# A two-layer gated cross-attention model on one core: one product for the half-filled chunk, and four smaller moves

**Profile.** The page is one execution under the profiler, slowest core; times in us unless marked ns, Lnnn a source line. Parts: engine busy times, 40 slices in busy tenths (PEclk is TensorE's granted clock), DMA queues, the critical chain, the costliest instruction groups (busy, mean ns, idle before and its releaser), DMA issues.

```text
span 424.3 us, 6897 instructions
## 1 busy us (share of the span) xinstructions
PE 387.4 (91%) x2258; PEld 336.1 (79%) x2258; DVE 302.2 (71%) x612; ACT 220.7 (52%) x441; POOL 174.2 (41%) x201
## 2 busy tenths in 40 slices
PE   4888989989977987969999999999999999999994
PEld 3777879979967977958788778888787888888883
DVE  5699888777755777677777676665877666666664
ACT  3577866556455653545655544445444444444431
POOL 5954332512435113247534343554353444353510
PEclk9999899989998999999999999999999999999999
DMA  5911211110000110032221211223223243323101
GB/s 132 274 45 49 50 28 31 50 44 0 2 0 10 21 20 3 4 110 76 75 76 54 72 50 63 76 74 108 70 85 100 86 133 104 103 84 111 39 0 49
DMA packets 20818, 27.16 MB, mean 64 GB/s; under 512 B 10928, under 2 KB 13616, under 8 KB 20784
## 3 DMA queue, kind: packets, MB, share of 16 engines
q1 hardware_dynamic: 20784, 26.73, 21.7%
HBM read 24.36 MB, written 1.05 MB: 60 GB/s over the span
## 4 chain that ended last, share of the span: by engine, by line
PE 48%; DVE 4%; ACT 1%; SPq 1%; issue 1%; DMA 1%; POOL 0%; DVEq 0%; ACTq 0%
PE bank L1298 14%; PE bank L1300 14%; PE bank L1299 14%; PE bank L1195 1%; SPq L461 1%; PE bank L1218 1%; PE bank L1176 1%; PE bank L1156 1%; PE bank L1385 1%; DMA kbd<-khl 1%; DVE t_t L1012 0%; DVE h_t L1018 0%; DVE t_t L999 0%; DVE hl L1023 0%; POOL wl L558 0%
## 5 line engine op out<-in xcount | busy, mean ns | idle before, releaser
L558 POOL TENSOR_TENSOR wl<-wraw,wh 128x768 fp32r<-128x768 f32 x48 | 88.8, 1850 | 105.1 <-DVE hl L1023 105.1
L1298 PE MATMUL bank<-xh,wh 128*128 128x512 f32 (+1 forms) x288 | 108.5, 377 | 2.8 <-DVE t_t L999 2.7
L1300 PE MATMUL bank<-xh,wl 128*128 128x512 f32 (+1 forms) x288 | 102.5, 356 | 0.0
L1299 PE MATMUL bank<-xl,wh 128*128 128x512 f32 (+1 forms) x288 | 102.3, 355 | 0.0
L656 ACT ACTIVATE hh<-h_t 128x512 fp32r<-128x512 f32 (+1 forms) x72 | 40.3, 560 | 98.7 <-DVE h_t L1018 81.2
L1298 PEld LDWEIGHTS bank<-xh,wh 128*128 128x128 f32 x288 | 54.9, 191 | 10.7 <-DVE t_t L999 2.2
L1023 DVE TENSOR_TENSOR hl<-h_t,hh 128x512 fp32r<-128x512 f32 (+1 forms) x72 | 43.4, 603 | 24.8 <-ACT hh L656 24.7
L1300 PEld LDWEIGHTS bank<-xh,wl 128*128 128x128 f32 x288 | 54.6, 190 | 7.9
L1299 PEld LDWEIGHTS bank<-xl,wh 128*128 128x128 f32 x288 | 55.0, 191 | 6.7
L999 DVE SCALAR_TENSOR_TENSOR t_t<-s_t,bank 128x512 f32<-128x512 f32 (+1 forms) x72 | 42.9, 595 | 23.6 <-ACT s_t L791 23.0
L1298 PE MATMUL bank<-hh,wh 128*128 128x512 f32 (+1 forms) x144 | 51.6, 359 | 8.7 <-DVE x L1034 5.3
(11 more groups left out here) (106 smaller groups left out, 571.9 us busy)
## 6 DMA issues: line engine op xcount, KB each, us to landing
wraw<-w SPq DMA_DIRECT2D x54, 384.0 KB, 3.1
kbd<-khl SPq DMA_DIRECT2D x80, 8.0 KB
out<-x SPq DMA_DIRECT2D x8, 128.0 KB, 2.5
kbd<-khl SPq DMA_DIRECT2D x40, 16.0 KB
x<-x_in SPq DMA_DIRECT2D x2, 256.0 KB, 3.7
ctx_v<-ctx_in SPq DMA_DIRECT2D x2, 256.0 KB, 6.2
x<-x_in SPq DMA_DIRECT2D x1, 512.0 KB, 5.6
ot<-sel_in SPq DMA_DIRECT2D x1, 512.0 KB, 5.2
```

Source lines behind the costliest of these rows:

```text
L558: ops.tensor_tensor(wl[:, slot, :], wraw[:, i % WRAW, :], wh[:, slot, :].bitcast(F32), ALU.subtract).then_inc(F.w_split, 1)
L1298: nc.tensor.matmul(o, wh[:, slot, w_sl], rh, start=first, stop=False, skip_group_check=reopened)
L1299: nc.tensor.matmul(o, wh[:, slot, w_sl], rl, start=False, stop=False, skip_group_check=reopened)
L1300: return nc.tensor.matmul(o, wl[:, slot, w_sl], rh, start=False, stop=stop, skip_group_check=reopened)
```

**Timings so far.**

| | us |
|---|---|
| median of 3 runs | 424.72 |
| lowest, highest | 422.61, 425.23 |
| the profiled execution, in all | 426.17 |
| its span | 424.3 |

**Computes.**

```python
x = x + tanh(g_xattn[0]) * L0_xattn(layernorm(x), ctx, ctx)    # 32 q heads, 8 kv heads
x = x + tanh(g_ffn[0])   * L0_ffn(layernorm(x), ...)           # int32 weights: (wq - 128) * scale
x = x + tanh(g_xattn[1]) * L1_xattn(layernorm(x), ctx, ctx)    # 16 heads, 4 groups, projection Wc, bc
x = x + tanh(g_ffn[1])   * L1_ffn(layernorm(x), ...)           # 32 experts, top 8, inner size 96
# L0_ffn:  down(silu(gate(x)) * up(x)), inner size 704
# L1_ffn:  sum over experts of weight[t, e] * down_e(silu(gate_e(x)) * up_e(x)), weight 0 outside the top 8
```

**Modification.**

1. **Half chunk.** The host puts the last 64 rows of up into the padding rows of the gate chunk, so that one product gives gate in partitions 0 to 63 and up in 64 to 127, both in bank `UB`. In steps 5, 11, 17 and 23 PE's `gate` returns at once, and the one product stands where up stood. Tanh, the DVE step and the multiply read from `UB`; the padding rows of the down weights are 128 so that they give zero.
2. **q of layer 1 sooner.** What stood at the end of the step before each start (first q transposes, layer norm of tile 1, `q_copy`, the second q split) stands one step earlier; only `power` of tiles 2 and 3 stays.
3. **Low weights of dense chunks on GpSimd.** ACT first makes a float copy (`w_float`, into the new `wf`) one tick before the high part, which is now a copy of it; GpSimd subtracts in the ticks in which DVE did it. The raw buffer is free after the float copy.
4. **Weighing ahead of up.** In MoE steps DVE multiplies the mask into `t_t` first and up last; `h_full` becomes `weighed`, and ACT's rounding waits for `m_done`. `spread` moves from inside `down` of the previous step to before `up` (behind it in step 24).
5. **Last sums by rows.** The down products of steps 70 and 71 are made with tokens on the output partitions. `take_out` of the last pass runs after step 69 without the gate scale; eight fp32 matmuls (`open_rows`) with `ot` as weights and the identity moving put these sums, transposed, into banks 2 and 3 before the last up; `down_rows` adds onto them, twelve matmuls of 256 columns per step; DVE then scales and adds two tiles at a time.

```diff
+def halved(s):
+    return s < MOE0 and s % F0 == F0 - 1
+def gate_bank(s):
+    return UB if halved(s) else GB
...
             def load(i):
                 if i >= WRAW:
-                    sp.wait_ge(F.w_split, i - WRAW + 1)
+                    sp.wait_ge(F.wf_ready if i - WRAW < F0 else F.w_split, i - WRAW + 1)
...
         # gpsimd, tick0
+                if n >= 4 and (n - 4) % 3 == 0 and (n - 4) // 3 < F0:
+                    w_low((n - 4) // 3)
...
         # gpsimd and scalar, after a step
+                if s + 2 in START:
+                    q_split(A[1], START[s + 2] * HT + 1)
                 if s + 1 in START:
                     t = START[s + 1] * HT
                     power(A[1], t + 2, t + 4)
-                    q_split(A[1], t + 1)
...
-                if s + 1 in START:
-                    layer_norm(A[1], START[s + 1] * HT + 1)
-                    q_copy(A[1], START[s + 1] * HT)
+                if s + 2 in START:
+                    layer_norm(A[1], START[s + 2] * HT + 1)
+                    q_copy(A[1], START[s + 2] * HT)
...
+            def w_float(i):
+                act.wait_ge(F.w_loaded[i % WRAW], 16 * (i // WRAW + 1))
+                if i >= 2:
+                    act.wait_ge(F.w_split, i - 1)
+                nc.scalar.activation(wf[:, i % 2, :], wrawi[:, i % WRAW, :], ACT.Copy, bias=-ZERO_POINT
+                                     ).then_inc(F.wf_ready, 1)
+                if 2 <= n < 2 + 3 * F0 and (n - 2) % 3 == 0:
+                    w_float((n - 2) // 3)
...
         # vector
+            def weigh(s):
+                k = s % 2
+                dve.wait_ge(F.sg_done, s + 1)
+                dve.wait_ge(R.spread_done, (pass_of(s) - QP) * QUADS + quad(s) + 1)
+                ops.tensor_tensor(t_t[:, k, :], bank[MASK][:], t_t[:, k, :], ALU.mult).then_inc(F.weighed, 1)
...
+                if halved(s):
+                    ops.scalar_tensor_tensor(h_t[0:HALF, k, 0:w], bank[UB][HALF:P, 0:w], suh[0:HALF, c:c + 1],
+                                             t_t[0:HALF, k, 0:w], ALU.mult, ALU.mult).then_inc(F.m_done, 1)
...
         # tensor, step s
+                if s == STEPS - 1:
+                    open_rows()
                 for k, n in beside(s, 0):
                     tick(k, n)
+                if s > MOE0 and (s - MOE0) % CPQ == 0:
+                    spread(s)
                 up(s)
+                if s == MOE0:
+                    spread(s)
                 if s:
-                    down(s - 1)
+                    down_rows(s - 1) if by_rows(s - 1) else down(s - 1)
                 for k, n in beside(s, 1):
                     tick(k, n)
-                if s + 1 in START:
-                    q_transposes(A[1], START[s + 1] * HT)
-            down(STEPS - 1)
-            for t in range(HT):
-                back_tile(QP + 1, t)
+                if s + 2 in START:
+                    q_transposes(A[1], START[s + 2] * HT)
+            down_rows(STEPS - 1)
...
+            def open_rows():
+                pe.wait_ge(F.ot_act, KC * QP + 2)
+                pe.wait_ge(F.ot_dve, 2)
+                pe.wait_ge(F.x_done, TT + HT)
+                for t in range(HT):
+                    for h in range(KC):
+                        nc.tensor.matmul(bank[BACK[1][t]][:, t % 2 * DM + h * P:t % 2 * DM + (h + 1) * P],
+                                         ot[:, h, t * P:(t + 1) * P], ident[:], start=(t % 2 == 0 and h == 0), stop=False,
+                                         skip_group_check=True)
```

More of the change, by code:

```diff
@@ L137, in backs, with ups, by_rows @@
     return p * QT if p < QP else TT + (p - QP) * HT
+def halved(s):
+    return s < MOE0 and s % F0 == F0 - 1
+def ups(s):
+    return sum(not halved(i) for i in range(s + 1))
+def gate_bank(s):
+    return UB if halved(s) else GB
 def width(s):
     return QTOK if s < MOE0 else BLK
+def by_rows(s):
+    return s >= STEPS - ROWS
 def quad(s):
@@ L733, in w_high @@
                 if i < F0:
-                    nc.scalar.activation(wh[:, i, :], wrawi[:, i % WRAW, :], ACT.Copy, bias=-ZERO_POINT
-                                         ).then_inc(F.wh_ready, 1)
+                    act.wait_ge(F.wf_ready, i + 1)
+                    copy(wh[:, i, :], wf[:, i % 2, :]).then_inc(F.wh_ready, 1)
                 else:
@@ L814, in take_out @@
                 else:
-                    copy(ot[:, 0, :], bank[DB[p][0]][:], tg[:, 3:4]).then_inc(F.ot_act, 1)
+                    copy(ot[:, 0, :], bank[DB[p][0]][:], tg[:, 3:4] if p == QP else 1.0).then_inc(F.ot_act, 1)
             def route_exp(h):
@@ L1011, in multiply @@
                 else:
-                    ops.tensor_tensor(t_t[:, k, :], bank[UB][:], t_t[:, k, :], ALU.mult).then_inc(F.m_done, 1)
-            def weigh(s):
-                k = s % 2
-                dve.wait_ge(F.m_done, s + 1)
-                dve.wait_ge(R.spread_done, (pass_of(s) - QP) * QUADS + quad(s) + 1)
-                ops.tensor_tensor(h_t[:, k, :], bank[MASK][:], t_t[:, k, :], ALU.mult).then_inc(F.h_full, 1)
+                    dve.wait_ge(F.weighed, s - MOE0 + 1)
+                    ops.tensor_tensor(h_t[:, k, :], bank[UB][:], t_t[:, k, :], ALU.mult).then_inc(F.m_done, 1)
             def split_h(s):
@@ L1039, in add_tile, with add_pair @@
                 dve.wait_ge(F.back_done, backs(p) + t + 1)
-                ops.tensor_tensor(x[:, tile, :], bank[BACK[p - QP][t]][:, 0:DM], x[:, tile, :], ALU.add).then_inc(F.x_done, 1)
+                ops.tensor_tensor(x[:, tile, :], bank[BACK[0][t]][:, 0:DM], x[:, tile, :], ALU.add).then_inc(F.x_done, 1)
+            def add_pair(i):
+                t0 = tiles(QP + 1)[2 * i]
+                dve.wait_ge(F.pair_done, i + 1)
+                ops.scalar_tensor_tensor(x[:, t0:t0 + 2, :], bank[BACK[1][2 * i]][:].rearrange("p (t d) -> p t d", d=DM),
+                                         tg[:, 3:4], x[:, t0:t0 + 2, :], ALU.mult, ALU.add).then_inc(F.x_done, 2)
             def route(h):
@@ L1115, in _ @@
             split_h(STEPS - 1)
-            take_out(QP + 1)
-            for t in range(HT):
-                add_tile(QP + 1, t)
+            for i in range(HT // 2):
+                add_pair(i)
         @block.tensor
@@ L1316, in gate, with projection @@
                     pe.wait_ge(F.sg_done, s)
[L1317 removed]
+                projection(s, GB, 0).then_inc(F.g_done, 1)
+            def projection(s, b, at):
+                tok = tokens(pass_of(s))
                 for h in range(KC):
[L1319 removed]
+                    done = product(bank[b][:, 0:width(s)], slice(at + h * P, at + (h + 1) * P), slot_of(s), xh[:, h, tok],
                                    xl[:, h, tok], h == 0, h == KC - 1)
[L1321 removed]
+                return done
             def up(s):
@@ L1327, in up @@
                     pe.wait_ge(F.m_done, s)
-                tok = tokens(pass_of(s))
-                for h in range(KC):
-                    done = product(bank[UB][:, 0:width(s)], slice(DM + h * P, DM + (h + 1) * P), slot_of(s),
-                                   xh[:, h, tok], xl[:, h, tok], h == 0, h == KC - 1)
-                done.then_inc(F.u_done, 1)
+                if halved(s):
+                    if s < F0:
+                        pe.wait_ge(F.w_split, s + 1)
+                    projection(s, UB, 0).then_inc(F.g_done, 1)
+                else:
+                    projection(s, UB, DM).then_inc(F.u_done, 1)
             def down(s):
@@ L1364, in back_tile, with down_row, down_rows @@
                 pe.wait_ge(F.ot_dve, p - QP + 1)
-                if t >= 2 or p > QP:
-                    pe.wait_ge(F.x_done, backs(p) + t - 1 if p == QP else backs(p))
+                if t >= 2:
+                    pe.wait_ge(F.x_done, backs(p) + t - 1)
                 for h in range(KC):
-                    done = nc.tensor.transpose(bank[BACK[p - QP][t]][:, h * P:(h + 1) * P], ot[:, h, t * P:(t + 1) * P],
+                    done = nc.tensor.transpose(bank[BACK[0][t]][:, h * P:(h + 1) * P], ot[:, h, t * P:(t + 1) * P],
                                                ident[:])
                 done.then_inc(F.back_done, 1)
+            def open_rows():
[7 more added lines that the diff above has]
+                                         skip_group_check=True)
+            def down_row(s, t, hs, ws):
+                return nc.tensor.matmul(bank[BACK[1][t]][:, t % 2 * DM:(t % 2 + 1) * DM], hs[:, s % 2, t * P:(t + 1) * P],
+                                        ws[:, slot_of(s), 2 * DM:3 * DM], start=False, stop=last(s), skip_group_check=True)
+            def down_rows(s):
+                pe.wait_ge(F.hh_ready, s + 1)
+                for t in range(HT):
+                    down_row(s, t, hh, wh)
+                    down_row(s, t, hh, wl)
+                pe.wait_ge(F.h_split, s + 1)
+                for t in range(HT):
+                    done = down_row(s, t, hl, wh)
+                    if last(s) and t % 2:
```

(3 more changed lines are left out.)

68 lines of the change are left out of this document (34 added, 34 removed).

**Predicted.** PE work bounds the MoE steps; before 184 us only waits count, plus the tail. Low weights 2.7, half chunk 0.3, q 3.8 and last sums 0.4 sum to 7.2 us; from the median 424.72 that gives 417.5, range 415 to 420.

**Effect.** Faster: a run takes 1.4% less time than it did.

The changed kernel takes 418.25 us (median of 4 runs, 417.54 to 419.41) against 424.93 before (4 runs, 422.61 to 425.23). The medians are 6.7 us apart; the ratio over all these runs is 0.9859, 95% interval 0.9833 to 0.9885, so 6.0 us less, from 4.9 to 7.1. In a second series it took 419.24 (6 runs) against 424.66, a ratio of 0.9878 (0.9849 to 0.9907). The profiled execution took 417.54 us with a span of 415.4; the one before had 424.3, 8.9 more. The two profiled executions are thus further apart than the medians, and part of what follows is about that.

The account below looks back on a forecast made before the run.

Parts of the forecast that it names:

- Low weights, 2.7 forecast: First attention and dense steps 0 to 2: 2.2 up to tile 4's scores, plus 0.9, less 0.4 us.
- The limit by the keys: First attention: SP's key pieces move ahead about 2.2 us, from 25.07 to 22.8, and no further, capping the gain.
- rival (b): First attention: ScalarE becomes the pace or keys do not move; low weights and half products give 0; 421 us, chance 0.17.
- The one meeting with VectorE for which 0.4 was taken off: Dense step 2: last low weights on GpSimd could hold VectorE's split of h by up to 1.85 us; 0.4 taken.
- Half chunk, 0.3 forecast: Steps 5, 11, 17, 23: one product fewer each; 0.3 us net in step 5, 0 elsewhere; bounds -1.5 and 3.1.
- Rival (c): Half-chunk steps: serial chain behind the one product costs 2.0 us each, 8.0 in all; 425.8 to 429 us, chance 0.08.
- q sooner, 3.8 forecast: Second layer's start: the 2.89 us wait on qs goes; 3.0 us plus 0.8 of clock, bounds 1.4 and 4.6.
- The "regained" 0.8: Matmuls at 131.18, long because the granted clock is low: 0.8 us counted as regained over the next matmuls.
- The hold of gate 13: Step 12: q transposes wait for qs and hold gate 13 about 1.0 us, costed at nothing under the 124.55 wait.
- Rival (d): Step 12: q's wait is replaced by one of nearly the same size, low clock behind it; 420.5 us, chance 0.13.
- Last sums by rows, 0.4 forecast: Tail: 1.5 from the shorter end plus 1.5 of waiting, less fp32 matmuls and ot; 0.5 net, 0.4 after stores.
- Weighing ahead, 0 forecast: MoE steps: same operations reordered, 0; last step's chain one 0.69 us operation shorter, counted under the last sums.

Follow-up runs that it names:

- second trace of the changed kernel: The changed kernel, nothing altered, run and profiled again in the second series: 419.24 us, 6 runs.
- the two runs on the loads: Changed kernel, loads 3 to 8 waiting for the low part: 422.70 us; kernel before, tile 3's key pieces issued ahead of the fourth weight load: 424.93 us.
- The undone part: Changed kernel with the low weights of the dense chunks back on VectorE and the float copies gone: 423.07 us, 12 runs.
- q alone: Kernel before with only layer norm, copy and transposes of the second layer's q one step sooner: 423.86 us, ratio 0.9969.
- q late: Changed kernel with first q transposes, second layer norm, q_copy and second q split back in the step before the start: 422.42 us.

**Why the prediction was right, step by step.**

The time, 418.25 us against 417.5 forecast, came out for mostly the forecast reasons, with one term too large and one cause of differences between executions that the working didn't have.

**Low weights, 2.7 forecast: about 2.5.** Step 4 is 3.8 us sooner in the second trace of the changed kernel (3.1 in the first, which has the low clock at 12 to 20), and 1.2 of it is the low clock in the profiled execution before. Of the 2.5, 1.8 is there by step 0 (2.2 forecast), and 0.7 comes in steps 0 to 4 (0.9 less 0.4). The limit by the keys was right in mechanism and size (train from 22.8 forecast, 22.67 seen), and the two runs on the loads show that it and VectorE's time bind together, where the prediction had taken the smaller of two separate limits. The wait at 41.42 is gone in its tick; the one now at 41.53 belongs to the next tick. ScalarE did not become the pace, rival (b): PE's waits for its exponential up to 60 us fell from 4.2 us in total to 2.4 in the second trace, the longest being 1.3 in both. The one meeting with VectorE for which 0.4 was taken off is there as well. The last of the six on GpSimd starts at 64.57 and VectorE's split of `h` 1.10 us behind it (changed kernel, timeline):

```profile
63.89 0.73 POOL L565 TENSOR_TENSOR qs<-xn,qs 128x256 fp32r<-128x256 f32 x1
...
64.57 1.84 POOL L584 TENSOR_TENSOR wl<-wf,wh 128x768 fp32r<-128x768 f32 x1
...
65.67 1.02 DVE L1056 TENSOR_TENSOR hl<-h_t,hh 128x256 fp32r<-128x256 f32 x1
```

It took 1.02 us, where the split at 54.59 took 0.41: 0.6 of VectorE's time lost; how much of that reached PE was not followed. The six themselves took 1.821 to 1.837 us each, none was held. The undone part's 3.8 us in the median is more than the 2.4 that its trace gives; 10 of its 12 runs had the low clock.

**Half chunk, 0.3 forecast: 0.65 in the trace, 0 in the medians.** Step 5 gave 0.35 with the wait on `t_t` ahead of gate 6 as said, 0.53 at 76.97; steps 17 and 23 gave nothing, as said. Step 11 was put at 0 and gave 0.3. Rival (c)'s serial chain is there, as the waits for `t_t` of 0.53 us ahead of gate 6 and 0.98 ahead of gate 12 (108.28), where the kernel before has 0.59 and none; but it takes back less than the product saves.

**q sooner, 3.8 forecast: 2.0, and 0.3 at the second start.** This is the mis-sized term. The step that failed is "the transposes of probabilities that started at 132.18 start at 129.2", 3.0 us. In the changed kernel's first trace they start at 124.03; less the 5.1 us by which the step before was ahead, the difference is 3.05, the number forecast. But in the kernel before, two groups of matmuls between the wait and that point ran at low clock, 1.10 and 1.20 us for what takes 0.60 and 0.73 after. From start to start, 130.43 to 132.18 is 1.75 us, where such a pair takes about 1.0 at full clock. Some 0.75 of the 3.0 is therefore clock, and the 0.8 "regained" was counted on top of it. In executions in which the clock falls near this place in both kernels (the second trace, and q alone) the gain is 2.0 us from step 12 to 15, and 0.3 more at steps 24 to 28, where the prediction had nothing. The "regained" 0.8 is a matter of chance: a low stretch stands near steps 12 to 14 in all four traces with q late, and in seven of the ten with q sooner; where it is missing, as in the first trace, the gain is 3.5. In waits: 2.89 goes, 1.35 arrives at 123.37, ahead of the scores, since VectorE's shift of an earlier tick still has to read their bank. It is one step later than the sign that the prediction had listed against itself, "a wait in step 13 behind the 124.55 one", but of that kind; the prediction had put VectorE's lateness at the transposes, not at the scores. The hold of gate 13 was right: 1.68 us of waiting at 114.47, gate 13 1.3 us less ahead than up 12, and 0.2 of it left at up 13. But what took it up was the waits of 0.82 and 0.78 us for `t_t` and `ot` that stood there before, not the one on `x`, which kept its 1.36. Rival (d) is half true: a wait of 1.68 us at step 12 and one of 1.35 at step 14 stand for the 2.89, but they took the place of other waits too, so that 2.0 us remain as gain.

**Last sums by rows, 0.4 forecast: 0.5.** From the last down product to the end of the last add are 2.99 us (409.46 to 412.45), 2.9 forecast, 4.4 before. No wait on `hl` stands ahead of it. The eight fp32 matmuls took 1.81 us (404.57 to the next product at 406.38), inside 1.7 to 3.4 and less than the 2.2 taken. By these sizes 1.2 us should have come, and 0.5 did. What the working lacked: PE stands 0.16 us ahead of the fp32 matmuls, the last up takes 1.48 us in place of 1.36 and the down product of step 70, in twelve matmuls, 1.60 in place of 1.36, and SP starts the stores 0.78 us behind the start of the adds, 0.45 before, as it now waits for a pair of tiles. That is 0.85 in all; the stand of PE that went was 0.2 longer than the 1.5 taken.

**Weighing ahead, 0 forecast: 0.2 by step 70, and the condition of the 0.5 above.** The prediction counted its shorter chain into the last sums, and that was right: with the rows and without it the end is 0.7 us longer. What it had not seen is that it gains nothing without the rows either.

**Sum.** 2.5 + 0.65 + 2.0 + 0.3 + 0.5 + 0.2 = 6.2 us, by the traces at equal clock, against 6.0 (4.9 to 7.1) by the ratio; forecast 7.2. What q was given too much, the other parts made up for in part, and the rest is within the runs' spread; that the time came as near as 0.8 us is partly luck. The step "that execution lies 1.5 above the median" was taken as an offset of no consequence. The low clock doesn't explain it, as its mean of 0.988 is that of most runs of the kernel before, whose median is 424.83 from 0.983 to 0.990; the 0.8 us lost between steps 32 and 40 explain about half. The rest stays open.

**What to carry to other kernels.**

Look for the waits that PE has for a bank: an add that VectorE does one tick later than it could, with idle time in between, was worth 2.8 us of span here together with the other quarters' adds. Where two limits (a queue and an engine) lie within a microsecond of each other, test the edit that moves both, since one alone gives little or nothing: so it was with the keys and VectorE, and at the end with the rows and the order of weighing. Before costing a row of the trace read the granted clock over it, and take durations and starts from rows at the same clock, or the clock's loss is counted as a wait's.

**What was not expected of the hardware.**

The stretches of low clock aren't tied to a place: in executions of the same program they stood at 160 us in one (0.57) and at 116 in another (0.69), behind waits of PE of 1.99 and 1.68 us, and the same waits in the other execution had none behind them. In the kernel before, the medians run from 422.6 to 426 us with the mean clock from 0.996 to below 0.983. In the profiled pair here the two at 40 and 92 us made up 2.8 of the 8.9 us of difference in span.

The meeting of two-input operations on GpSimd and VectorE has a second place that the prediction hadn't seen, the keys of the second layer (changed kernel, timeline):

```profile
125.94 2.04 POOL L447 TENSOR_TENSOR kbd<-khl,a_kmask 128x512 fp32r<-128x512 f32 x2
...
126.94 1.32 DVE L1056 TENSOR_TENSOR hl<-h_t,hh 128x256 fp32r<-128x256 f32 x1 [0.49 <-ACT hh L685]
```

VectorE's split of `h` takes 1.32 us, 0.9 more than its 0.41. The Trainium skill (SBUF — State Buffer, section "Who interferes with whom") says that whichever of the two starts first holds the shared port for its whole instruction and the other stands. The trace agrees roughly at 65.67, where the split ends 0.28 us behind GpSimd's end at 66.41 (0.41 would be its whole length), and at 126.94, where it ends 0.28 behind the second of the two. Of the six low weights one met a VectorE operation with two inputs in SBUF, and beside the other five none of VectorE's operations was longer than elsewhere.
